# Dense attention: ScalarE does the upper clip and the exponential, VectorE the lower clip and the count in one operation

## What was changed

ScalarE reads the scores from PSUM and writes relu(5 - s/8) to `sc`, which is 5 minus the score after its upper clip. It then takes exp(5 minus that). VectorE does one operation: the larger of the exponential and exp(-5), times the count. The old VectorE clip is gone; the clip's semaphore is now counted up by ScalarE. A tile `five` of one column, set by VectorE at the start, holds the bias, and ScalarE waits for it. ScalarE's order is: clip of step c+2, exponential of step c+1; TensorE's program is the same.

```diff
+                            act.wait_ge(five_in, 1)
+
+                            def clamp(b, c, w):
+
+                                s = b * CHUNKS + c
+                                act.wait_ge(s_done, s + 1)
+                                act.wait_ge(sum_mm, s + 1)
+                                nc.scalar.activation(sc[:, c % SR, 0:w], ps_s[c % SR][:, 0:w], ACT.Relu,
+                                                     bias=five[:, 0:1], scale=-1.0 / 8.0).then_inc(clipped, 1)
 
                             def exponential(b, c, w):
                                 act.wait_ge(clipped, b * CHUNKS + c + 1 + SR)
                                 nc.scalar.activation(sc[:, c % SR, 0:w], sc[:, c % SR, 0:w], ACT.Exp,
-                                                     scale=1.0 / 8.0).then_inc(exped, 1)
+                                                     bias=five[:, 0:1], scale=-1.0).then_inc(exped, 1)
 
                             def body(b, h, w, w_next):
                                 for c in range(CHUNKS):
-                                    ahead(exponential, b, c + LAG, w, w_next)
+                                    ahead(clamp, b, c + 2, w, w_next)
+                                    ahead(exponential, b, c + 1, w, w_next)
...
-                            def clip(b, c, w):
-                                s = b * CHUNKS + c
-                                dve.wait_ge(s_done, s + 1)
-                                dve.wait_ge(sum_mm, s + 1)
-                                dve.tensor_scalar(sc[:, c % SR, 0:w], ps_s[c % SR][:, 0:w], 40.0, -40.0,
-                                                  ALU.min, ALU.max).then_inc(clipped, 1)
+                            dve.memset(five[:, :], 5.0).then_inc(five_in, 1)
 
                             def pick(b, c, w):
                                 s = b * CHUNKS + c
                                 dve.wait_ge(exped, s + 1)
-                                dve.tensor_tensor(sc[:, c % SR, 0:w], sc[:, c % SR, 0:w],
-                                                  adj[:, c, bass.ds(b * DB, w)], ALU.mult).then_inc(probs_in, 1)
+                                dve.scalar_tensor_tensor(sc[:, c % SR, 0:w], sc[:, c % SR, 0:w], math.exp(-5.0),
+                                                         adj[:, c, bass.ds(b * DB, w)], ALU.max, ALU.mult).then_inc(probs_in, 1)
 
                             def body(b, h, w, w_next):
                                 for c in range(CHUNKS):
-                                    ahead(clip, b, c + 2, w, w_next)
                                     pick(b, c, w)
```

More of the change, by code:

```diff
@@ L1 @@
 from contextlib import ExitStack
+import math
 import concourse.bass as bass
@@ L1271, in dense_attention @@
                 sc = scope.enter_context(nc.sbuf_tensor("sc", [P, SR, DB], F32))
+                five = scope.enter_context(nc.sbuf_tensor("five", [P, 1], F32))
+                five_in = sem("d1_five_in")
                 ps_s = [ps[:, n * BANK:(n + 1) * BANK] for n in range(SR)]
@@ L1336, in exponential @@
                                 nc.scalar.activation(sc[:, c % SR, 0:w], sc[:, c % SR, 0:w], ACT.Exp,
-                                                     scale=1.0 / 8.0).then_inc(exped, 1)
+                                                     bias=five[:, 0:1], scale=-1.0).then_inc(exped, 1)
                             def body(b, h, w, w_next):
                                 for c in range(CHUNKS):
-                                    ahead(exponential, b, c + LAG, w, w_next)
+                                    ahead(clamp, b, c + 2, w, w_next)
+                                    ahead(exponential, b, c + 1, w, w_next)
                                 act.wait_ge(sum_mm, (b + 1) * CHUNKS + SR)
                                 nc.scalar.copy(agg[0:D + 1, bass.ds(b * DB, w)], ps_v[h][:, 0:w]).then_inc(sum_in, 1)
-                            for c in range(LAG):
-                                exponential(0, c, DB)
+                            clamp(0, 0, DB)
+                            clamp(0, 1, DB)
+                            exponential(0, 0, DB)
                             over_dests(act, body)
@@ L1366, in pick @@
                                 dve.wait_ge(exped, s + 1)
-                                dve.tensor_tensor(sc[:, c % SR, 0:w], sc[:, c % SR, 0:w],
-                                                  adj[:, c, bass.ds(b * DB, w)], ALU.mult).then_inc(probs_in, 1)
+                                dve.scalar_tensor_tensor(sc[:, c % SR, 0:w], sc[:, c % SR, 0:w], math.exp(-5.0),
+                                                         adj[:, c, bass.ds(b * DB, w)], ALU.max, ALU.mult).then_inc(probs_in, 1)
                             def body(b, h, w, w_next):
                                 for c in range(CHUNKS):
-                                    ahead(clip, b, c + 2, w, w_next)
                                     pick(b, c, w)
-                            clip(0, 0, DB)
-                            clip(0, 1, DB)
                             over_dests(dve, body)
```

## The computation

```python
qk = x @ qk_w.T + qk_b
v = x @ v_w.T + v_b
scores = jnp.sum(qk[dst] * qk[src], axis=-1) / math.sqrt(64)
scores = jnp.clip(scores, -5.0, 5.0)
seg_max = jax.ops.segment_max(scores, dst, num_segments=n)
e = jnp.exp(scores - seg_max[dst])
seg_sum = jax.ops.segment_sum(e, dst, num_segments=n)
attn = e / seg_sum[dst]
out = jax.ops.segment_sum(attn[:, None] * v[src], dst, num_segments=n)
```

## Where the time went without the edit

| what | value |
| --- | --- |
| median time, lowest and highest of 3 runs | 1832.5 us, 1830.34 to 1849.16 |
| profiled execution: its own time, its span | 1856.55 us, 1854.8 us |
| dense attention in the span | 1157 to 1368 us, 211 us |
| busy there: TensorE matmul, VectorE, ScalarE | 208.34, 206.34, 105.98 us |
| granted TensorE clock there (share of full) | 0.97 |
| ScalarE function table loads there | 1, of 1.28 us |

### One profiled run, no edit

How to read it: one execution, slowest core, us unless ns; L and a number is a source line. 1 busy time by engine, 2 the same in 40 slices (tenths; PEclk the granted TensorE clock), 3 DMA queues, 4 the chain that set the end, 5 groups by cost and what they waited for, 6 DMA issues and landing times. The chain is left out here.

```text
span 1854.8 us, 27187 instructions
## 1 busy us (share of the span) xinstructions
PE 1221.2 (66%) x7492; PEld 873.3 (47%) x7493; DVE 1020.6 (55%) x2033; ACT 763.5 (41%) x1972; POOL 854.6 (46%) x844
## 2 busy tenths in 40 slices
PE   3566666666566666566666645999973775876780
PEld 2455555555455555455555533333342554556340
DVE  5876555555555555555555524999974001005448
ACT  0566555555555555555555402445430000002560
POOL 6777777777777777777777740000000001000000
PEclk8788877777777777777777755899976886885895
DMA  4343433333333333333333300000024984850000
GB/s 84 79 109 99 104 88 86 91 87 92 91 92 91 92 91 92 91 92 91 92 91 90 90 25 2 1 1 0 1 80 161 393 339 193 349 239 0 1 0 17
DMA packets 158782, 181.20 MB, mean 98 GB/s; under 512 B 128755, under 2 KB 131170, under 8 KB 155810
## 3 DMA queue, kind: packets, MB, share of 16 engines
q1 hardware_dynamic: 129920, 151.05, 24.2%
q0 software_dynamic: 26464, 28.43, 7.1%
q10 hardware_dynamic: 2242, 0.21, 0.1%
HBM read 138.27 MB, written 41.35 MB: 97 GB/s over the span
## 5 line engine op out<-in xcount | busy, mean ns | idle before, releaser
L229 POOL DMA_INDIRECT rows_b<-in_x,src_idx x806 | 800.9, 994 | 254.4 <-issue 245.3
L1053 ACT ACTIVATE hot_p<-hot_p,w_lo 128x128 f16<-128x128 f16 x1056 | 327.6, 388 | 218.9 <-DVE hot_p L1155 217.8
L1120 PE MATMUL ps<-hot_dst,msg_b 128*66 128x16 f32 x1612 | 161.7, 249 | 372.5 <-ACT msg_b L1061 367.8
L1109 PE MATMUL ps<-hot_key,hot_p 128*128 128x225 f16 x2112 | 347.9, 337 | 0.0
L1120 PEld LDWEIGHTS ps<-hot_dst,msg_b 128*66 128x66 f32 x1612 | 152.8, 194 | 398.3 <-issue 383.4
L1109 PEld LDWEIGHTS ps<-hot_key,hot_p 128*128 128x128 f16 x2112 | 266.3, 126 | 54.4
L1432 PE MATMUL ps<-wm,nodes 128*128 128x288 f16 x1100 | 174.7, 328 | 102.4 <-PEq L644 53.0
L1098 PE MATMUL ps<-hot_key,hot_p 128*128 128x225 f16 x1056 | 202.6, 353 | 6.2 <-DVE hot_key L1160 6.2
L1160 DVE TENSOR_TENSOR hot_key<-iota_key,key_two 128x678 f16<-128x678 f16 x352 | 180.4, 512 | 46.0 <-DVE hot_key L1160 25.2
L1432 PEld LDWEIGHTS ps<-wm,nodes 128*128 128x128 f16 x1100 | 117.7, 108 | 159.1 <-DMA wm<-weight_matrix 54.4
L1738 POOL MEMSET agg<- 128x3328 f32 x3 | 8.6, 2871 | 374.1 <-PEq L1743 215.1
(11 more groups left out here) (240 smaller groups left out, 1243.5 us busy)
## 6 DMA issues: line engine op xcount, KB each, us to landing
wm<-weight_matrix SPq DMA_DIRECT2D x22, 3600.0 KB, 12.2
weight_matrix<-w_out SPq DMA_DIRECT2D x88, 450.0 KB, 2.7
attr_b<-in_edge_attr SPq DMA_DIRECT2D x89, 288.0 KB
rows_b<-in_x,src_idx POOLq DMA_INDIRECT x806
x<-in_x SPq DMA_DIRECT2D x1, 768.0 KB
out<-x SPq DMA_DIRECT2D x2, 384.0 KB
arena<-in_src SPq DMA_DIRECT2D x1, 384.0 KB
arena<-in_dst SPq DMA_DIRECT2D x1, 384.0 KB
```

Of the source, the lines that this page charges most:

```text
L229: pool.indirect_dma_start(rows_b[:, g % RB, j, :], None, ins["x"], bass.IndirectOffsetOnAxis(ap=src_idx[:, t:t + 1], axis=0)).then_inc(gat ...
L1053: last = nc.scalar.activation(hot_p[:, s, 2, j, :], hot_p[:, s, 0, j, :], ACT.Copy, scale=w_lo[:, bass.ds(u * UT + j, 1)])
L1109: mm = pe.matmul(into, lhsT=hot_p[:, s, part, i * BT + j, :], rhs=cols, start=(j == 0 and part == 1), stop=(j == BT - 1 and part == 2))
L1120: mm = pe.matmul(ps_agg[:, j // SG, :], lhsT=msg_b[:, k % 2, j, :], rhs=hot_dst[:, k % 2, j, :], start=(j == 0), stop=(j % SG == SG - 1 or ...
```

## On the chip

Change in run time: +0.81%.

The changed kernel took 1863.8 us, the median of 20 runs (1846.12 to 1869.33), against 1851.7 us for 20 runs of the kernel before (1830.34 to 1856.9). The medians differ by 12.1 us and the means (1862.8 and 1847.9 us) by 14.9 us. The ratio of all runs is 1.0081, with a 95% interval of 1.0054 to 1.0107: slower by about 15 us, a little under 1%. The 1832.5 us known ahead was the median of three runs, two of which lay at the low end of that spread.

What follows compares the result with a forecast made beforehand. TensorE was taken to bound the 150 wide steps at 1.29 us, so no gain there; narrow steps (0 to 5 us) and start (1 to 2 us) summed to +0 to +5, likeliest +2 us: 1834 us, range 1826 to 1849.

Steps and rivals of the forecast that it cites:

- the narrow steps: 25 narrow steps, VectorE's 0.39 us each before: two ScalarE operations should take 0.40 to 0.6 us, losing 0 to 5 us.
- TensorE bounds the wide steps: 150 wide attention steps: TensorE takes 1.29 us, VectorE's floor is 1.20 us, so relieving VectorE gains nothing.
- two ScalarE operations fit in a wide step: Wide attention steps: ScalarE's two operations take 1.06 to 1.26 us, still under TensorE's 1.29 us.
- The feared table reloads: ScalarE alternating table loads of 1.28 us for relu and exponential: far worse than the named slowdown, given little weight.
- the sum: Whole change: wide steps unchanged, narrow steps and start losing a little, together +0 to +5 us, likeliest +2 us.
- The way to a slower kernel that was named: Wide steps: ScalarE's operations don't overlap, 1.40 us against 1.29, adding 17 us to 1850 us; slower overall 0.13.
- The 1 to 2 us feared at the start: Attention start: two ScalarE operations and a wait for the bias precede the first count, perhaps losing 1 to 2 us.

## Review

### Why the prediction was wrong about the size

**The main cause.** The changed kernel is about 0.8% slower because ScalarE's order lets the copy of a finished block hold up the next block, and because two ScalarE operations set the narrow steps. In the traces the attention stage grew from 211.9 to 222.6 us. The block ends take 6.9 us of it: ScalarE has only one exponential of the next block done when it waits for the old block's last sum, and TensorE then loses about 1.2 us until copy, clip, exponential and count have run one after the other. The 24 narrow steps take 3.5 us. With the same operations, but ScalarE three steps further ahead, the stage was 215.8 us. With only the narrow block put back to its old division of work it was 219.1 us. With both it was 211.9 us, and the kernel's time equal to that before, ratio 0.9992 (0.9972 to 1.0012).

**Right: TensorE bounds the wide steps, so taking an operation from VectorE gains nothing there.** The prediction read 1.29 us from TensorE's starts and 1.20 us as VectorE's own pace. A wide step is 1.29 us in both kernels; with one score matmul left out of the kernel before it fell to 1.20 us. VectorE was about 98% busy there (206.34 of 211 us) and still did not set the pace: its durations overlap (0.68 us each, but 1.20 us from one clip over a count to the next), and it began a clip as its score came (score's end 1229.67, clip's start 1229.70).

**Right: two ScalarE operations fit in a wide step.** Predicted were 1.06 to 1.26 us a pair; the trace has clips 1199.44 - 1198.25 = 1.19 us apart while ScalarE catches up after a copy. The Trainium skill, "ScalarE: Activation LUTs", section "What ACT_TABLE_LOAD costs", adds about 93 ns for a bias read through a pointer; the trace agrees, with 724 ns for the wide exponential against 630 ns for the one without such a bias. The feared table reloads did not come: one load, 1.28 us, stands in the stage, as before. The same page of the Trainium skill, section "Table sets: the hidden batching unit", has relu in every set, and the trace agrees as far as this one pairing goes.

**Right: the narrow steps.** A loss of 0 to 5 us was predicted; it was 3.5 us, 24 steps of 0.545 instead of 0.40 us. The 0.39 us that the prediction read for the old step is the time from the first start to the last end of 13 exponentials, divided by 13; from start to start it is 0.40.

**Wrong, and the step that failed: the sum had no term for the block ends.** The prediction added up +0 to +5 us, likeliest +2, from the paces of the engines over a step, the narrow steps and the start. It used the copy of a finished block only to read how soon ScalarE starts its next operation (0.53 us after the exponential's start) and did not ask what the copy waits for. In the old trace it followed the exponential there without a wait, since four exponentials of the next block stood ahead of it; the diff cuts that to one. The missing term measured 6.9 us, and the stage lost 10.7 us in all. The way to a slower kernel that was named, 1.40 us a step for two operations that don't overlap and pay 0.07 us each for waits, was not what happened: a wide step stayed at 1.29 us, and an exponential starts before the clip ahead of it ends (1198.83, the clip until 1198.94). The 1 to 2 us feared at the start did not come either: first score to first sum took 6.98 us against 6.97.

**Wrong too, and the larger part of the miss: the level.** The forecast of 1834 us stood on 1832.5 us, three runs of a kernel whose 20 runs range from 1830.34 to 1856.9 with a median of 1851.7. The profiled execution's own 1856.55 us was a sign of that. Of the 29.8 us between forecast and result 19.2 are this base: the unchanged kernel's own median lies above the forecast's range of 1826 to 1849 us, and the same range moved up by 19.2 us would have held the result. The rest is that the change cost 12.1 us between the medians, where 1.5 were added. Where the level comes from, no run tested. The six traces differ most behind the stage, in work that no edit touches: that part took 463.7 us at a mean granted clock of 0.81, 475.0 us at 0.78 and 486.2 us (the kernel before) at 0.75.

The trace's 10.7 us lies within the interval of the measured 0.54 to 1.07% (10 to 20 us). With both losses taken away the interval of the ratio leaves room for a third one of at most 0.12%, about 2 us.

### What to carry to other kernels

When work moves to an engine, compare its pace with the bound, and then walk through its program order once: what stands behind each wait, and how many steps of ready work the others have while it waits. An operation that waits for the end of a chain, like the copy of a finished block, belongs behind enough work of the next block to cover the way back, here three more steps, and fewer were not tried. And a change worth 0.5% of a kernel is read from the start and end of its own stage in two traces: 20 executions of the kernel before spread over 26.6 us, while the change cost the stage 10.7.

### What the runs showed of the hardware that was not expected

VectorE's first count of the stage took 3.42 us in the kernel before (0.68 us is usual) and 2.51 us in the changed one. Both ended about 0.5 us after GpSimd's two additions of 3.6 us at the start of the stage: at 1163.65 with GpSimd done at 1163.12, and at 1163.02 with GpSimd done at 1162.47. VectorE's clips out of PSUM ran at 0.69 us in the same time. It reads as if the count, which has both its inputs in SBUF, had waited for GpSimd. The kernel with one score matmul bears that out: there the first count fell between the two additions. It ended at 1154.07, 0.55 us after the first addition (1153.52), and the second addition took 3.89 instead of 3.57 us; the second count then took 3.45 us and ended at 1158.04, 0.55 us after that addition (1157.49). No run took GpSimd's work away, so the cause is not shown. It would explain why two ScalarE operations ahead of the first count cost nothing at the start.

```profile
1159.55 3.57 POOL L1325 TENSOR_TENSOR y<-x,rows 128x1600 f32<-128x1600 f32 x1
...
1160.23 3.42 DVE L1367 TENSOR_TENSOR sc<-sc,arena 128x512 f32<-128x512 f32 x1
```

```profile
1158.90 3.57 POOL L1329 TENSOR_TENSOR y<-x,rows 128x1600 f32<-128x1600 f32 x1
...
1160.51 4.32 DVE L1377 SCALAR_TENSOR_TENSOR sc<-sc,arena 128x512 f32<-128x512 f32 x4 [4.16 <-ACT sc L1349]
```

The first two lines are the start of the stage in the timeline of the kernel before, the others in that of the changed kernel; the 4.32 us are four counts together, the first of them 2.51 us.
